# One decoder layer on one core: early fetches moved, the maxima's rows sent in one transfer by ScalarE, three projections shifted

## Chip, cores and metric

One core of one Trainium2 chip. The metric is the device time of one execution in microseconds, the median of three runs. Engines are named as in the profile: PE (TensorE matmul), PEld (its weight loads), DVE (VectorE), ACT (ScalarE), POOL (GpSimd), SP (SyncE, which only issues transfers here). "ACTq" and "SPq" are the instruction queues of ACT and SP: a transfer that ACT issues takes time on ACTq, in which the next activation can't be handed out.

## The reference

Eight sequences of 256 tokens with 256 features go through three layers, each followed by a residual and a layer norm:

```python
# 1. self-attention, 16 heads of 16, each query sees the 64 keys up to itself
qkv = x @ Wqkv.T + bqkv
scores = einsum('bhid,bhjd->bhij', q, k) / sqrt(16)
probs = softmax(where(mask, scores, -inf))
x = layernorm(x + (probs @ v) @ Wo.T + bo)
# 2. attention to a context of 256 tokens, relu on q, k, v, causal mask, q added, inner layer norm
# 3. mixture of 8 experts, 2 per token, at most 160 tokens per expert and group
```

## The kernel before

A **unit** is one attention layer of one sequence. There are 16, in a fixed order (`UNITS`): number 0 to 3 are the self-attention of sequences 0 to 3 (s0 to s3), 4 is the context attention of sequence 0 (c0), 5 is s4, then c1, s5, c2, s6, c3, s7 and c4 to c7. After them the experts run in 16 passes.

A unit goes through these steps, named as in the code:

- `QS`, `KS`, `VS` (context units: `QC`, `KC`, `VC`): the projections on PE, with features (or tokens) on partitions. For `QS` and `KS` PE reads the sequence's transposed input `xT` (the loads x0, x1, x2, x3 fill its places, x3 the third place of `cT`).
- `SQ`, `SK` (`SC`, `CK`): DVE or POOL splits the float32 result into three bf16 parts, and SP copies the parts into a **stack** in `arena`, six transfers of 128 KB for q and six for k: a head's stacked parts lie on 96 partitions, so that one matmul gives a float32-like product. There are four stacks (`PAIRS`).
- `N`, 12 jobs: the scores with queries on partitions; DVE takes the row maxima (`negm`).
- `MP`, `MT`: DVE splits the negated maxima into three bf16 parts, PE transposes them, ACT copies the 48 x 256 result to `mT`. Then the **rows of the maxima** are sent from `mT` into partitions 96, 97 and 98 of the q stack, under a constant one in the k stack, so that the next matmul subtracts the maxima. For units 0 to 2 (`ROWS_BY_ACT = 3`) ACT issues these transfers, from unit 3 on SP does.
- `T`, 12 jobs: the scores again, with keys on partitions and 99 rows, so the maxima are already off; ACT takes the exponential to `probs`. The first job waits for all rows of the maxima (`m_rows`).
- `PV` (4), `YA`, `YB`, then for a self-attention unit `Y2`, `WO`, `R3`, `L3` (output projection, residual, layer norm).

The order is written out by hand. Each step has a slot (`in_order`, PLAN), the steps are sorted by slot, and each engine walks the same list and does its part of each step. A unit is 12 slots long and starts at slot `first_slot(k)`. `SOONER` moves `T` and what follows it forward for units 0 to 2. Because an engine does its steps strictly in this order, a step that waits holds up all that stands behind it on its engine, transfers to be issued included.

Transfers are issued by SP (stacks, next `xT` and `cT` loads: `LX`, `LC`, and the rows of the maxima from unit 3) and by ACT (`LD`: the loads of `LOADS`, that is x1, x2, x3, V's weights `wv`, the bias and scale `rows`, output weights `wo`, the context weights `ck`, `cq`, `cv`, contexts c0 and c1, the router's `wr`; `XL`: the residual's input `xres`; `clear`, the zeroing of the experts' table, 650 KB in each of four transfers, at the step `XB` of units s4 to s7). `XB` on POOL adds a bias to `xres` and waits for its transfer.

Of the kernel before, what the change touches and what calls it, by code (L numbers as in the profile page):

```python
# [56 lines left out]
LOADS = ((-20, "x1"), (-16, "one_s"), (-4, "one_c"), (-3, "x2"), (-2.9, "wv"), (-2.8, "rows"), (11.84, "x3"), (16, "wo"), (20.5, "ck"), (21, "c0"),  # L57
         (26, "cq"), (40, "c1"), (41, "cv"), (50, "wr"))
# [3 lines left out]
SOONER = {0: 6.05, 1: 4, 2: 2}  # L62
ROWS_BY_ACT = 3
# [26 lines left out]
def in_order():  # L90
# [7 lines left out]
    for k, (layer, b) in enumerate(UNITS):  # L98
        n0 = first_slot(k)
        sooner = SOONER.get(k, 0)  # L100
        if layer == "s":
            for later, earlier in X_BEFORE.items():
                if earlier == b:
                    add(n0 + (14.6 if b == 0 else 9.6), "LX", UNIT_OF["s", later])
            if b == 3:
                add(n0 + 9.7, "LC", UNIT_OF["c", 2])
            add(n0 + (14 if b == 0 else 8), "XL", k)
            for at, name in ((-12.4, "QS"), (-12.35, "SQ"), (-12.3, "KS"), (-12.2, "SK")) if b == 2 else ((-19, "QS"), (-18, "SQ"), (-17.5, "KS"), (-16.5, "SK")):
                add(n0 + at, name, k)
            for at, name in ((11.85 if b == 0 else 8.5, "VS"), (20, "XB"), (34 - sooner, "Y2"), (35 - sooner, "WO"), (36 - sooner, "R3"), (36.8 - sooner, "L3")):  # L110
                add(n0 + at, name, k)
# [77 lines left out]
def attention_and_experts(nc: bass.Bass, a, out):  # L189
    with ExitStack() as ctx:  # L190
# [171 lines left out]

        def walk(handlers):
# [13 lines left out]
        def _(sp):  # L377
# [35 lines left out]
            def MT(k, n, layer, b):  # L413
# [3 lines left out]
                for i in range(MR):  # L417
                    sp.dma_start(stack["q", k % PAIRS][KR + i:KR + i + 1, :, :], mT[i * H:(i + 1) * H, k % 2, :])\
                        .then_inc(m_rows[k % 2], 16)
# [44 lines left out]
        def _(pe):  # L464
# [100 lines left out]
            def T_(k, j, layer, b):  # L565
                q, ks = stack["q", k % PAIRS], stack["k", k % PAIRS]
                if j == 0:
                    pe.wait_ge(m_rows[k % 2], 16 * MR * (k // 2 + 1))
                    if k < PAIRS:
                        pe.wait_ge(ones_in[k], 16)  # L570
# [128 lines left out]
        def _(act):  # L699
# [47 lines left out]
            def MT(k, n, layer, b):  # L747
                bank = computed(act, "MT", k)
                wait(act, m_rows[k % 2], 16 * MR * (k // 2))
                nc.scalar.activation(mT[:, k % 2, :], bank[0:MR * H, :].bitcast(BF16)[:, 0:T], ACT.Copy).then_inc(released("MT", k), 1)  # L750
                if k < ROWS_BY_ACT:
                    emptied(act, "MT", k)
                    for i in range(MR):
                        nc.scalar.dma_start(stack["q", k % PAIRS][KR + i:KR + i + 1, :, :], mT[i * H:(i + 1) * H, k % 2, :])\
                            .then_inc(m_rows[k % 2], 16)
# [45 lines left out]
            def LD(i, n, layer, b):  # L801

                what = LOADS[i][1]
                if what in ("x1", "x2", "x3"):
                    to = int(what[1])
                    if to == 2:
                        act.wait_ge(stacked["k"][0], SIDE)
# [17 lines left out]
            def XL(k, n, layer, b):  # L825
                nc.scalar.dma_start(xres[:, b * QT:(b + 1) * QT, 0:D], x_v[:, b * QT:(b + 1) * QT, :]).then_inc(xres_in[b], 16)
# [496 lines left out]
```

## Time and profile before

| | us |
|---|---|
| median of 3 runs | 625.91 |
| lowest, highest | 622.7, 629.24 |
| the profiled execution: time | 624.59 |
| the profiled execution: span, first to last instruction | 622.8 |
| PE busy in the span | 520.7 (84%) |
| DVE, ACT, POOL busy | 338.3, 218.9, 146.8 |
| mean granted TensorE clock | 0.941 of full speed |

The span is cut into stages by the places where PE stands still early on; a row of a wait says how long an engine stood before an instruction and which event ended that. A transfer is seen by its issue on ACTq or SPq and by the time from there to its landing. Clock 1.0 is 2.4 GHz, 0.5 is 1.2 GHz.

### The profile page before, as it was taken

The numbers are of one execution on the slowest core, as the hardware profiler recorded it, in microseconds if no ns is written. First come the engines' busy times: TensorE is split into PE (matmuls) and PEld (weight loads), VectorE is DVE, ScalarE is ACT, GpSimd is POOL, SyncE is SP. The second block draws the span as 40 slices with busy tenths as digits, with TensorE's granted clock in tenths as the row PEclk, the third lists the DMA queues.
The fourth block names the chain that finished last, engine by engine and source line by source line (L and its number), as shares of the span: only waits on it lengthen the run. The fifth ranks groups of instructions, "written<-read, shape, count | busy, mean of one in ns | idle before, by whom it ended". The sixth has DMA issues, their size and how long they took to land. (4 is left out here: it accounts for less than half of the span.)

```text
span 622.8 us, 12856 instructions
## 1 busy us (share of the span) xinstructions
PE 520.7 (84%) x5092; PEld 404.9 (65%) x5092; DVE 338.3 (54%) x952; ACT 218.9 (35%) x491; POOL 146.8 (24%) x160
## 2 busy tenths in 40 slices
PE   5179487959989989989999879799798999999960
PEld 4047265737666667767767656477587888888850
DVE  3547343746677877877677967684263202232114
ACT  2004125234445544544554625453521111232103
POOL 4000003002103004004104166000123755132330
PEclk9669779989999999999999989799999999999995
DMA  2999935693595585585449556345666634888214
GB/s 87 118 145 140 161 62 87 116 106 43 78 136 97 76 132 99 85 120 101 96 54 157 79 109 189 52 162 196 224 233 228 202 52 76 247 300 244 23 20 137
DMA packets 58840, 78.97 MB, mean 127 GB/s; under 512 B 9454, under 2 KB 52077, under 8 KB 55708
## 3 DMA queue, kind: packets, MB, share of 16 engines
q1 hardware_dynamic: 42236, 39.57, 41.1%
q10 hardware_dynamic: 10400, 33.29, 16.9%
q0 software_dynamic: 6144, 5.29, 5.3%
q8 instruction: 40, 0.66, 0.5%
q14 instruction: 20, 0.16, 0.1%
HBM read 40.32 MB, written 13.74 MB: 87 GB/s over the span
## 5 line engine op out<-in xcount | busy, mean ns | idle before, releaser
L956 DVE TENSOR_REDUCE negm<-nat 128x4 f32<-128x512 f32 (+2 forms) x192 | 120.0, 641 | 88.7 <-PE nat L532 86.5
L769 ACT ACTIVATE probs<-byk 128x512 f32<-128x512 f32 (+1 forms) x192 | 105.8, 562 | 116.0 <-PE byk L532 114.3
L532 PE MATMUL nat<-arena 96*128 96x128 bf16 (+2 forms) x512 | 73.8, 248 | 0.0
L532 PE MATMUL byk<-arena 99*128 99x128 bf16 (+2 forms) x512 | 71.8, 242 | 0.0
L532 PEld LDWEIGHTS nat<-arena 96*128 96x128 bf16 x512 | 46.9, 102 | 16.3 <-issue 3.2
L532 PEld LDWEIGHTS byk<-arena 99*128 99x128 bf16 x512 | 45.7, 99 | 18.1 <-issue 1.1
L1212 POOL TENSOR_TENSOR resk<-fk,parts_k 128x512 f32<-128x512 f32 x8 | 9.3, 1158 | 182.3 <-ACT fk L708 125.8
L528 PE MATMUL nat<-window_q,identb 128*128 128x384 bf16 (+1 forms) x96 | 35.9, 374 | 18.8 <-DMA arena<-parts_k 13.7
L528 PE MATMUL byk<-window_k,identb 128*128 128x384 bf16 (+1 forms) x96 | 34.2, 356 | 18.1 <-DMA arena<-mT 17.7
L670 PE MATMUL work<-yn_T,arena 128*128 128x160 f32 x256 | 40.1, 305 | 2.4 <-DVE r_s L1123 2.4
L670 PE MATMUL work<-woT,arena 128*128 128x160 f32 x256 | 39.8, 304 | 0.0
L528 PE MATMUL nat<-causal_q,identb 128*128 128x256 bf16 (+1 forms) x96 | 30.3, 315 | 10.2 <-DVE negm L956 5.6
L670 PEld LDWEIGHTS work<-yn_T,arena 128*128 128x128 f32 x256 | 35.6, 190 | 3.4 <-DVE r_s L1123 2.6
L478 PE MATMUL work<-xT,ws 128*128 128x256 f32 x112 | 30.9, 433 | 6.9 <-DMA xT<-in_x_T 6.9
L670 PEld LDWEIGHTS work<-woT,arena 128*128 128x128 f32 x256 | 35.5, 190 | 0.9
L1252 POOL DMA_INDIRECT expert_x<-xres,put x32 | 31.9, 995 | 12.6 <-issue 7.8
L528 PE MATMUL byk<-causal_k,identb 128*128 128x256 bf16 (+1 forms) x96 | 30.2, 315 | 0.8 <-ACT probs L769 0.7
L478 PEld LDWEIGHTS work<-xT,ws 128*128 128x128 f32 x112 | 23.9, 220 | 10.9 <-issue 5.8
L684 PE MATMUL work<-arena,ws 128*128 128x256 f32 x128 | 29.1, 380 | 0.7 <-ACT ws L859 0.7
L1221 POOL TENSOR_TENSOR xres<-xres,rows 128x512 f32<-128x512 f32 x8 | 10.2, 1269 | 82.1 <-DMA xres<-in_x 82.1
L684 PE MATMUL work<-arena,xT 128*128 128x256 f32 x128 | 29.1, 380 | 0.0
L596 PE MATMUL pv<-probs,v_c 128*32 128x128 f32 (+1 forms) x512 | 28.1, 338 | 0.7 <-ACT probs L769 0.7
(189 smaller groups left out, 895.3 us busy)
## 6 DMA issues: line engine op xcount, KB each, us to landing
arena<-parts_q SPq DMA_DIRECT2D x96, 128.0 KB, 5.1
arena<-parts_k SPq DMA_DIRECT2D x96, 128.0 KB, 5.4
arena<-in_ffn_wi ACTq DMA_DIRECT2D x12, 1024.0 KB, 5.5
arena<-in_ffn_wo ACTq DMA_DIRECT2D x12, 1024.0 KB, 8.4
expert_x<-ranked ACTq DMA_DIRECT2D x4, 650.0 KB, 4.9
v_s<-expert_x SPq DMA_DIRECT2D x20, 130.0 KB
xres<-in_x ACTq DMA_DIRECT2D x8, 256.0 KB, 5.5
token_y<-xres SPq DMA_DIRECT2D x8, 256.0 KB, 5.0
```

The source lines that it names most:

```text
L478: last = nc.tensor.matmul(bank[:, m * T:(m + 1) * T], w[:, c, m0 + m * P:m0 + (m + 1) * P], tokens[:, c, :], start=(c == 0), stop=(c == C ...
L528: nc.tensor.matmul(bank[:, 0:heads * w].rearrange("p (h t) -> p h t", t=w)[:, :, at:at + mw], identb[:, :], mask[:, :, :].broadcast_to([P, ...
L532: last = nc.tensor.matmul(bank[:, i * w:(i + 1) * w], lhsT, rhs, start=False, stop=(i == heads - 1), skip_group_check=True)
L596: last = nc.tensor.matmul(pv[32 * j:32 * j + 32, o + cols[0]:o + cols[1]], vone[layer][:, b % 2, kt, 4 * g + j, :], probs[:, g % 2, j, src ...
L670: mm = nc.tensor.matmul(bank[:, i * CAP:(i + 1) * CAP], wi[e % WSLOTS][:, c, f * P:(f + 1) * P], xeT[x % 2][:, c, :], start=(c == 0), stop ...
L684: nc.tensor.matmul(bank[:, 0:D], hT[x % 2][:, f, 0:P], wo[e % WSLOTS][:, f, :], start=(f == 0), stop=(f == FC - 1))
L769: nc.scalar.activation(dst, src, ACT.Exp, scale=0.25).then_inc(exp_ready, 1)
L956: V.tensor_reduce(dst, src, AX, ALU.max, negate=True).then_inc(nat_free[job % 2], 1)
L1212: link(g_.tensor_tensor(resk[:, :, :], fk[:, :, :], p[0], ALU.subtract))
L1221: g_.tensor_tensor(x_b, x_b, bo.unsqueeze(1).broadcast_to([P, QT, D]), ALU.add).then_inc(xb_ready, 1)
L1252: pool.indirect_dma_start(out=x_dram, out_offset=bass.IndirectOffsetOnAxis(ap=put[:, col:col + 1], axis=0), in_=xres[:, tile, :], in_offse ...
```

## The change

- The loads x2, `wv` and `rows` stand right behind x1 and wait for the landing of x0 (x2 waited for the k stack of unit 0 before).
- The rows of the maxima go in one transfer of three partitions instead of three of one each; ACT issues it for units 0 to 11, SP for 12 to 15.
- `XL` and the loads x3, `wo`, `ck`, `c0`, `cq`, `c1`, `cv`, `wr` stand right behind the `MT` step of units 0 to 3 (`XL` of every later unit too); `clear` is issued just before `XL` of its unit instead of at `XB`.
- `QS` and `KS` of unit 2 stand a little earlier: `QS` now before `MT` of unit 0. `VS` of unit 0 and the load x4 (`LX`) stand 2.1 and 1 slots later.
- `SOONER` of units 0 and 1 is smaller, so that their `T`, `PV`, `YA` to `L3` stand 0.95 and 0.6 slots later.
- The two memsets of `vone` (`one_s`, `one_c`) stand behind the splits of unit 1 on DVE.

```diff
-LOADS = ((-20, "x1"), (-16, "one_s"), (-4, "one_c"), (-3, "x2"), (-2.9, "wv"), (-2.8, "rows"), (11.84, "x3"), (16, "wo"), (20.5, "ck"), (21, "c0"),
-         (26, "cq"), (40, "c1"), (41, "cv"), (50, "wr"))
+LOADS = ((-20, "x1"), (-19.9, "x2"), (-19.8, "wv"), (-19.7, "rows"), (-3, "one_s"), (-2, "one_c"), (11.52, "x3"), (11.58, "wo"),
+         (24.7, "ck"), (24.75, "c0"), (24.8, "cq"), (38.3, "c1"), (38.4, "cv"), (50.1, "wr"))
-SOONER = {0: 6.05, 1: 4, 2: 2}
-ROWS_BY_ACT = 3
+SOONER = {0: 5.1, 1: 3.4, 2: 2}
+ROWS_BY_ACT = 12
...
-                    add(n0 + (14.6 if b == 0 else 9.6), "LX", UNIT_OF["s", later])
+                            add(n0 + (15.6 if b == 0 else 9.6), "LX", UNIT_OF["s", later])
-            add(n0 + (14 if b == 0 else 8), "XL", k)
-            for at, name in ((-12.4, "QS"), (-12.35, "SQ"), (-12.3, "KS"), (-12.2, "SK")) if b == 2 else ((-19, "QS"), (-18, "SQ"), (-17.5, "KS"), (-16.5, "SK")):
+            add(n0 + {0: 11.56, 1: 12.65, 2: 13.25}.get(b, 14.05), "XL", k)
+            for at, name in ((-12.9, "QS"), (-12.45, "SQ"), (-12.4, "KS"), (-12.3, "SK")) if b == 2 else ((-19, "QS"), (-18, "SQ"), (-17.5, "KS"), (-16.5, "SK")):
-            for at, name in ((11.85 if b == 0 else 8.5, "VS"), (20, "XB"), (34 - sooner, "Y2"), (35 - sooner, "WO"), (36 - sooner, "R3"), (36.8 - sooner, "L3")):
+            for at, name in ((13.95 if b == 0 else 8.5, "VS"), (20, "XB"), (34 - sooner, "Y2"), (35 - sooner, "WO"), (36 - sooner, "R3"), (36.8 - sooner, "L3")):
...
             def MT(k, n, layer, b):
                 if k < ROWS_BY_ACT:
                     return
                 emptied(sp, "MT", k)
-                for i in range(MR):
-                    sp.dma_start(stack["q", k % PAIRS][KR + i:KR + i + 1, :, :], mT[i * H:(i + 1) * H, k % 2, :])\
-                        .then_inc(m_rows[k % 2], 16)
+                sp.dma_start(stack["q", k % PAIRS][KR:KR + MR, :, :], rows_of_maxima(k)).then_inc(m_rows[k % 2], 16)
...
+        def rows_of_maxima(k):
+            return mT[0:MR * H, k % 2, :]
...
             def T_(k, j, layer, b):
-                    pe.wait_ge(m_rows[k % 2], 16 * MR * (k // 2 + 1))
+                    pe.wait_ge(m_rows[k % 2], 16 * (k // 2 + 1))
...
             def LD(i, n, layer, b):
                     if to == 2:
-                        act.wait_ge(stacked["k"][0], SIDE)
+                        act.wait_ge(x_in[0], 16)
...
             def XL(k, n, layer, b):
+                clear(k, n, layer, b)
```

Around the first rows of maxima, PE's order (unit in brackets) changes from `N`(0) last job, `MT`(0), `QS`(2), `KS`(2), `VS`(0), `T`(0) first job, `N`(1) first job to `N`(0) last job, `QS`(2), `MT`(0), `KS`(2), `N`(1) first job, `T`(0) first job, `N`(1), `T`(0), `VS`(0). Before `T`(1) PE now also does the third job of `N`(2).

## Rows read from the trace of the kernel before

**Rows 1.** Busy time by stage: PE, PEld, DVE, ACT, POOL, then PEclk, DMA share, GB/s.

```profile
69.86:80.38 10.52, 0.01 (x2) 0.01 (x1) 0.00 (x0) 0.60 (x1) 1.26 (x1) 0.55 1.13 163
139.14:435.00 295.86, 267.98 (x2526) 198.66 (x2527) 212.30 (x569) 138.84 (x312) 64.58 (x60) 0.98 0.61 108
```

**Rows 2.** Waits of PE over the span: total us, times, longest.

```profile
PE byk L528 <- DMA arena<-mT: 17.7, 4, 10.5
```

**Rows 3.** Timeline, 28 to 50 us: start, us, instruction, idle before it.

```profile
28.50 0.59 PE L528 MATMUL nat<-window_q,identb 128*128 128x512 bf16 x1 [13.72 <-DMA arena<-parts_k]
...
39.85 0.28 PE L561 MATMUL work<-identb,mp 128*128 128x128 bf16 x2 [1.61 <-DVE mp L967]
40.18 0.38 ACT L750 ACTIVATE mT<-work 48x256 bf16<-48x256 bf16 x1 [24.52 <-PE work L561]
40.58 1.85 ACTq L754 DMA_DIRECT2D arena<-mT  x3
41.27 6.56 PE L478 MATMUL work<-xT,ws 128*128 128x256 f32 x16 [1.13 <-DMA xT<-in_x_T]
45.14 0.84 ACT L708 ACTIVATE parts_q<-work,bias 128x256 bf16<-128x256 f32 x2 [4.59 <-PE work L478]
47.66 1.89 PE L485 MATMUL work<-ws,xT 128*128 128x256 f32 x8
47.98 0.34 ACTq L808 DMA_DIRECT2D cT<-in_x_T  x1
49.39 0.33 PE L528 MATMUL byk<-window_k,identb 128*128 128x384 bf16 x1
```

**Rows 4.** Transfers issued 28.3 to 30.2 us: KB each, us from issue to landing.

```profile
rows<-in_rows ACTq DMA_DIRECT2D x1, 640.0 KB, 16.4
...
ws<-in_w_s_v ACTq DMA_DIRECT2D x1, 256.0 KB, 14.8
```

**Rows 5.** Busy time in three stretches of 3 us, columns as in the first group.

```profile
6.00:9.00 3.00, 3.00 (x8) 2.37 (x9) 0.00 (x0) 0.00 (x0) 2.22 (x18) 1.00 0.00 0
24.00:27.00 3.00, 0.00 (x0) 0.00 (x0) 0.00 (x0) 0.00 (x0) 0.00 (x0) 0.50 1.17 119
45.00:48.00 3.00, 3.00 (x11) 2.45 (x10) 1.86 (x4) 0.91 (x3) 0.00 (x0) 0.66 0.04 8
```

**Rows 6.** Timeline around the first T of unit 1.

```profile
68.57 0.29 PE L561 MATMUL work<-identb,mp 128*128 128x128 bf16 x2 [1.16 <-DVE mp L967]
69.30 2.11 ACTq L754 DMA_DIRECT2D arena<-mT  x3
80.38 0.50 PE L528 MATMUL byk<-window_k,identb 128*128 128x384 bf16 x1 [10.51 <-DMA arena<-mT]
```

**Rows 7.** Context 0, issued on ACT at 64.41 us, to its landing.

```profile
cT<-in_ctx_T ACTq DMA_DIRECT2D x1, 256.0 KB, 11.5
```

**Rows 8.** Transfers of the maxima's rows issued 101 to 103.2 us.

```profile
arena<-mT ACTq DMA_DIRECT2D x3, 8.0 KB, 5.6
```

**Rows 9.** PE's timeline at the first T of units 2 and 3.

```profile
108.00 0.34 PE L528 MATMUL byk<-window_k,identb 128*128 128x384 bf16 x1 [2.16 <-DMA arena<-mT]
...
139.14 0.50 PE L528 MATMUL byk<-window_k,identb 128*128 128x384 bf16 x1 [4.86 <-DMA arena<-mT]
```

**Rows 10.** Transfer of the router's weights, issued at 130.25 us on ACT.

```profile
wr<-in_w_router ACTq DMA_DIRECT2D x1, 8.0 KB, 5.8
```

**Rows 11.** Transfers of the maxima's rows over the span: landing, and their issues on SP.

```profile
L418 SPq DMA_DIRECT2D arena<-mT x39: 547/589/639, 132.5 to 420.0; - x39
...
DMA to landing us min/median/max: 1.8/1.9/5.9
```

**Rows 12.** Waits of ACT, 45 to 435 us: total us, times, longest.

```profile
ACT probs L769 <- PE byk L532: 112.3, 72, 9.2
...
ACT x_T L744 <- issue: 2.1, 1, 2.1
```

**Rows 13.** Waits of the queue of SP over the span.

```profile
SPq L418 <- ACT mT L750: 109.8, 12, 15.3
```

More of the change, by code:

```diff
@@ L748, in MT @@
                 bank = computed(act, "MT", k)
-                wait(act, m_rows[k % 2], 16 * MR * (k // 2))
+                wait(act, m_rows[k % 2], 16 * (k // 2))
                 nc.scalar.activation(mT[:, k % 2, :], bank[0:MR * H, :].bitcast(BF16)[:, 0:T], ACT.Copy).then_inc(released("MT", k), 1)
@@ L752, in MT @@
                     emptied(act, "MT", k)
-                    for i in range(MR):
-                        nc.scalar.dma_start(stack["q", k % PAIRS][KR + i:KR + i + 1, :, :], mT[i * H:(i + 1) * H, k % 2, :])\
-                            .then_inc(m_rows[k % 2], 16)
+                    nc.scalar.dma_start(stack["q", k % PAIRS][KR:KR + MR, :, :], rows_of_maxima(k)).then_inc(m_rows[k % 2], 16)
             def T_(k, j, layer, b):
@@ L876, in _ @@
             walk({"QS": QS, "KS": KS, "KC": KC, "QC": QC, "XC": copy_out("XC", x1_T), "Y2": copy_out("Y2", yn_T, "WO"),
-                  "XR": copy_out("XR", x2_T, "RT"), "MT": MT, "T": T_, "PV": PV, "R1": R1, "R2": R2, "R3": R3, "GC": GC, "XB": clear, "XL": XL, "LD": LD, "WL": WL,
+                  "XR": copy_out("XR", x2_T, "RT"), "MT": MT, "T": T_, "PV": PV, "R1": R1, "R2": R2, "R3": R3, "GC": GC, "XL": XL, "LD": LD, "WL": WL,
                   "XT": XT, "H0": hidden("H0", range(0, 3)), "H2": hidden("H2", range(6, 8)), "FR": FR, "FN": FN})
```

## The prediction

> **What bounds the kernel now.** I read the stages first. From 139 us on PE works 268 of 296 us [rows 1], so the later part is a chain of PE work in a fixed order, and it starts as early as the early part lets it. There PE has one hole of 10.5 us, 69.86 to 80.38, with nothing on any other engine either, while the DMA share is at its top [rows 1]. The list of PE's waits names the holes of this kind: waits of the first `T` of a unit for the rows of the maxima, 17.7 us in four, the longest 10.5 [rows 2]. Three of them are to be seen, at units 1, 2 and 3: 10.51, 2.16 and 4.86 us [rows 6, 9]. The fourth is what is left, about 0.2. So after unit 3 there is nothing to win from these rows.
>
> Next, why the rows are late. By themselves they land 1.9 us after their issue [rows 11]. Unit 2's took 5.6 us [rows 8] although no other transfer of ACT was before them, and an 8 KB load that ACT issued at 130.25 us took 5.8 [rows 10]; both were issued while SP was sending a stack. So a small transfer lands about when everything issued before it, from either queue, has landed. Stacks move at 119 GB/s [rows 5], that is 131,072 B / 119 = 1.10 us for each of 12 transfers, 13.2 us a unit. Loads are faster: `wv` landed at 28.75 + 14.8 = 43.55 us and the 640 KB `rows` at 29.47 + 16.4 = 45.87 [rows 4], 2.3 us for 655,360 B, so 0.94 us for a 256 KB load. The DMA engines have nothing to do from 6 to 9 us and almost nothing from 45 to 48 (shares 0.00 and 0.04), and are saturated in between (1.17) and again up to 80 us [rows 1, 5]. The second idle gap is there because `QS`(2) starts only at 41.27 us, after waiting for x2, and runs slowly (16 matmuls in 6.56 us, against 8 in 1.89 at 47.66), so that the next stacks can't be issued before 48 us [rows 3].
>
> **The change, part by part.** *x2, `wv`, `rows` early.* ACT waits for x0, on which PE's first matmuls wait too, and has nothing else to do until PE's first result; the 1,152 KB take some 0.94 x 4.5 = 4.2 us plus a landing of 1.9, in the gap that begins at 6 us. Unit 0's stack lands just before `N`(0) begins at 28.50 [rows 3], so its 13.2 us of transfers begin at about 28.5 - 13.2 - 1.9 = 13.4, and this costs nothing; if the gap were too short, 1 us. The memsets moved on DVE lie in front of nothing that waits.
>
> *`QS`(2) before `MT`(0).* PE ended its last `N` at 39.85 - 1.61 = 38.24 us. With x2 there it goes on at once, without the waits of 1.61 and 1.13 us and at full clock: `QS`(2) to 40.15, `MT`(0) 0.3, `KS`(2) to 42.35, first `N`(1) 0.8 to 43.2 (unit 1's stack, no longer mixed with loads, lands 13.2 us after unit 0's, at 41.7). ACT takes `QS`(2)'s two activations (0.84, to 41.2), copies `mT` (0.38) and issues the rows for 1.85 / 3 = 0.62 us [rows 3], at 41.65. They land 1.9 us later [rows 11], plus what the new shape costs: one transfer of 48 pieces of 512 B to three partitions, which the trace doesn't have. Below, it costs nothing; above, as long as a stack transfer of 256 such pieces, 1.10 us. No row is nearer to one end, so I take 0.5. `T`(0) starts at about 44.1 instead of 49.39. `VS`(0), 1.9 us, then still has to come, and 0.8 of `N`(1) is already done, so the gain here is 5.3 - 1.1 = 4.2 us.
>
> The Trainium skill has a rule against the new shape: DMA: Bandwidth & Descriptors, section on why a DMA increments its semaphore by 16, says that a transfer is spread over the largest number of engines up to 16 that divides the slowest dimension of both sides. For 3 partitions from 48 that is three engines, 16 pieces each, and the price would be the upper end, 1.10; no run here shows which engines a transfer uses. By it the sum below is 3 x 0.6 = 1.8 us smaller at most.
>
> *Unit 1.* After the gap the DMA engines start again with x3, issued at 47.98 [rows 3] and now at about 42.3 (behind the rows), and are busy until unit 1's rows have landed at 80.38. That start is 5.7 us earlier. Of what was issued before these rows, three 256 KB loads (`xres`(1), `ck`, c0) now stand behind them: 3 x 0.94 = 2.8 us. That c0 took 11.5 us [rows 7] shows how full the engines were. So the rows are there at 80.38 - 5.7 - 2.8 + 0.5 = 72.4 us. PE reaches `T`(1) at about 67.2: `MT`(1) at 68.57 [rows 6] less 4.2, then two `N` jobs and a `PV`. The wait remains, with about 5 us, and DMA sets the time: 8.0 us earlier, and one `N` job (0.8) more done. **8.8 us** up to here; the 4.2 are part of that and not a second gain. Bounds: rows as late as the start of the DMA work alone gives, 5.7 + 0.8 = 6.5, and no wait left, 80.38 - 67.2 + 0.8 = 14.0.
>
> *Unit 2.* Three issues end 2 us after the copy; one goes where the first went, at 101.13, and lands 5.6 us later [rows 8], 107.2 with 0.5 for the shape, against 108.0 [rows 9]. With the other load issues of ACT now behind it: **1.0 us**, between 0 and 2.2 (the whole wait).
>
> *Unit 3.* The rows were issued by SP behind a context load from 132.5 us on [rows 11]; ACT can issue them right after the copy, at 130.65. The router's load beside it took 5.8 us [rows 10]: 136.4 + 0.5 = 136.9 against 139.14. **2.2 us**, between 1.6 and 4.9.
>
> *Units 4 to 11.* Nothing waits for the rows there. ACT now waits for the end of its copy (0.38) and issues (0.6), then `XL` and, in s4 to s7, a `clear`, all ahead of the next exponential. ACT stood 112 us waiting for PE before exponentials [rows 12], and PE asks for an exponential only two jobs later, so I charge **-0.5 us** for all eight. Above: three issues once held ACT for 2.1 us [rows 12] and PE for 1.3 of these; eight times that is 10. SP loses a step at which it stood 109.8 us [rows 13]; behind it stand stack transfers whose parts come later anyway, so nothing is won. A slot is about 296 us / 144 = 2.1 us (12 units [rows 1]). `XL` 6 slots later still lands before `XB`, 6 slots on; were it late, POOL would hold `CK` behind it. `clear` moves 12 us forward, into a stretch before the next context unit's stack. 0 for both.
>
> **Sum**: 8.8 + 1.0 + 2.2 - 0.5 = 11.5 us, from 624.59 to 613.1. The profiled execution lies 1.3 us below the median of the three runs, well within their spread of 6.5; I forecast **613**. The later stages move as they are, for no step there is tied to a time.
>
> **Rivals.** *The rows overtake the stacks* (602). If a transfer at the head of ACT's own queue didn't wait for SP's earlier ones, the three waits would go: PE reaches `T`(1) at 67.2 instead of 72.4 (5.2 more), and `T`(2) and `T`(3) 1.2 and 2.6 sooner than I have them; with the clock no longer falling to 0.55 in the hole [rows 1] and half of some 4 us of slow work after it saved, 11 us more. Against it stand the 5.6 and 5.8 us [rows 8, 10]; for it, that the order inside the backlog before unit 1's rows can't be read from these rows. The Trainium skill speaks for it: DMA: Bandwidth & Descriptors, section on queues, rings and completion order, says that each DMA engine alternates between the queues with work, a packet at a time. By that rule a single small transfer would pass a backlog; both rows disagree.
>
> *Only part comes through* (620). The new shape costs its 1.1 us or more and goes last in the backlog, so that unit 1's rows are 5.4 us earlier (with the job, 6.2), unit 2 wins nothing, unit 3 0.7 and ACT takes 2: 5 us. For it: SP's backlog before these rows is unit 3's whole stack.
>
> *ACT's new work is on the path* (629). In units 4 to 11 copy, drain, issue and `XL` hold the exponential, and the second `T` job after it waits. At 2 us a unit, 16 us would be lost against 12 gained. It decides from 1.5 us a unit. Against it: the slack of two jobs, about 3 us.
>
> **How the numbers follow.** My forecast 0.57, with 606 to 619 as its own range from the bounds above; overtaking 0.15; part 0.20; ACT 0.08. A range of 603 to 621 leaves out the last, half of the second and little else. About 1%, 6.3 us, is what a measurement of this kernel can tell from no change. Faster by over 1% is under 619.7: 0.57, 0.15 and a third of the part: 0.79. Within 1% is the rest of the part and a little of ACT's: 0.15. Slower: 0.06.
>
> **What would show it.** Right: the DMA engines busy from about 7 us on, no wait at `QS`(2), `T`(0) at about 44, the second DMA gap shorter, a wait of about 5 us before `T`(1), which starts at 72 to 73, under 1.5 us at unit 2 and some 2.5 at unit 3, and every later stage of the same length. Wrong: a first stack later than 28.5 us, rows landing much sooner than the stacks issued before them, or new waits of PE for exponentials in units 4 to 11.

## The result, and the profile after

The changed kernel takes 622.94 us (median of 20 runs, 619.12 to 626.44), the kernel before 625.53 (20 runs beside them). The ratio is 0.9953, with a 95% interval of 0.9932 to 0.9975: 2.6 to 3 us were won, where 11.5 were forecast. The profiled execution of after took 623.53, its span is 621.8 at a mean granted clock of 0.946; that of before was 1.1 us longer, so the two traces can be laid side by side.

First, where the time was won and lost again. `MT`, two short PE matmuls, comes once a unit and is a good milepost. Its starts, from PE's timeline (unit 5 is s4, unit 11 is s7, the last self-attention and the last unit whose rows ACT issues; unit 12 is c4):

| us | before | after | won so far |
|---|---|---|---|
| `MT`(1) | 68.57 | 62.69 | 5.9 |
| `MT`(2) | 100.37 | 94.05 | 6.3 |
| `MT`(3) | 129.92 | 127.86 | 2.1 |
| `MT`(4) | 160.23 | 154.49 | 5.7 |
| `MT`(5) | 185.09 | 181.02 | 4.1 |
| `MT`(12) | 343.54 | 342.02 | 1.5 |
| end of the span | 622.8 | 621.8 | 1.0 |

So 6.3 us were won by 94 us, 4.3 lost between units 2 and 3, 3.7 won, 1.7 lost, and 2.6 lost in units 5 to 11. These are two single executions: others of the same code reach `MT`(2) up to 4 us sooner, as the experiments show.

Stretches of after, with the columns of [rows 1]: the first idle gap [rows 5], the hole before `T`(1) [rows 1], the stretch from `MT`(2) to `MT`(3), 3 us in it, and `MT`(5) to `MT`(12); under them the last one as it was before.

```profile
6.00:9.00 3.00, 3.00 (x8) 2.37 (x9) 0.00 (x0) 0.00 (x0) 2.22 (x18) 1.00 0.73 224
64.73:73.84 9.11, 0.00 (x1) 0.01 (x1) 0.00 (x0) 0.60 (x1) 0.00 (x0) 0.58 1.14 169
94.00:127.90 33.90, 25.10 (x190) 18.61 (x188) 19.14 (x43) 12.13 (x27) 2.94 (x2) 0.90 0.68 98
109.00:112.00 3.00, 3.00 (x12) 2.30 (x11) 0.56 (x1) 1.09 (x2) 0.00 (x0) 0.50 1.18 122
181.00:342.00 161.00, 149.30 (x1414) 110.17 (x1411) 120.19 (x301) 79.14 (x182) 33.05 (x28) 1.00 0.64 101
```

```profile
185.10:343.50 158.40, 149.18 (x1413) 110.06 (x1410) 119.87 (x301) 79.21 (x182) 33.05 (x28) 1.00 0.65 102
```

The gap at 6 us is filled (DMA share 0.73, it was 0.00). The hole is still there with the DMA engines saturated, 1.4 us shorter. In the third row PE is busy 25.1 of 33.9 us. In the last PE's busy time is what it was before while the stretch is 2.6 us longer: PE waits more.

PE's waits over the span of after, as in [rows 2] (total us, times, longest):

```profile
PE byk L530 <- DMA arena<-mT: 12.7, 4, 9.1
PE work L474 <- DVEq L1001: 7.6, 5, 3.6
PE byk L530 <- ACT probs L769: 3.5, 6, 1.1
```

The rows of the maxima cost 12.7 us instead of 17.7. The other two, the wait for DVE's result before a transpose and the wait for exponentials, grew. Before they were:

```profile
PE work L472 <- DVEq L1000: 5.1, 5, 2.5
PE byk L528 <- ACT probs L769: 1.1, 3, 0.4
```

The early loads of after, issued 5 to 8 us (KB, us to landing), which were 14.8 and 16.4 [rows 4]:

```profile
rows<-in_rows ACTq DMA_DIRECT2D x1, 640.0 KB, 4.8
xT<-in_x_T ACTq DMA_DIRECT2D x1, 256.0 KB, 2.6
ws<-in_w_s_v ACTq DMA_DIRECT2D x1, 256.0 KB, 3.3
```

And after's timeline (start, us, instruction, idle before it), in five pieces:

```profile
28.52 0.58 PE L530 MATMUL nat<-window_q,identb 128*128 128x512 bf16 x1 [12.70 <-DMA arena<-parts_k]
...
36.92 1.92 PE L480 MATMUL work<-xT,ws 128*128 128x256 f32 x8
...
40.06 1.36 ACTq L755 DMA_DIRECT2D arena<-mT  x1
...
44.27 0.34 PE L530 MATMUL byk<-window_k,identb 128*128 128x384 bf16 x1 [1.33 <-DMA arena<-mT]
...
59.73 4.90 SPq L403 DMA_DIRECT2D arena<-parts_k  x6
...
63.42 0.74 ACTq L755 DMA_DIRECT2D arena<-mT  x1
...
73.84 0.50 PE L530 MATMUL byk<-window_k,identb 128*128 128x384 bf16 x1 [9.11 <-DMA arena<-mT]
...
95.56 0.47 ACTq L827 DMA_DIRECT2D xres<-in_x  x1
...
101.33 0.34 PE L530 MATMUL byk<-window_k,identb 128*128 128x384 bf16 x1 [0.84 <-DMA arena<-mT]
...
102.42 1.27 POOL L1222 TENSOR_TENSOR xres<-xres,rows 128x512 f32<-128x512 f32 x1 [11.08 <-DMA xres<-in_x]
...
102.67 1.57 DVE L927 TENSOR_TENSOR resq<-fq,parts_q 128x512 f32<-128x512 f32 x1
...
103.65 1.71 POOL L1228 TENSOR_TENSOR x<-x,rows 128x512 f32<-128x512 f32 x1
...
104.28 1.37 DVE L928 CAST parts_q<-resq 128x512 bf16<-128x512 f32 x1
105.68 0.69 DVE L929 TENSOR_TENSOR parts_q<-resq,parts_q 128x512 bf16<-128x512 f32 x1
...
108.19 1.11 PE L474 MATMUL work<-ident,ynat_s 128*128 128x128 f32 x4 [3.61 <-DVEq L1001]
...
135.08 0.34 PE L530 MATMUL byk<-window_k,identb 128*128 128x384 bf16 x1 [1.39 <-DMA arena<-mT]
...
322.08 0.73 ACTq L755 DMA_DIRECT2D arena<-mT  x1
...
322.85 0.45 ACTq L844 DMA_DIRECT2D expert_x<-ranked  x1
323.33 0.54 ACTq L827 DMA_DIRECT2D xres<-in_x  x1
...
324.62 0.39 PE L530 MATMUL byk<-causal_k,identb 128*128 128x512 bf16 x1 [1.14 <-ACT probs L769]
```

The first piece answers to [rows 3]: the first `N` starts where it did, `QS`(2) runs at 36.92 without a wait and at full clock, `T`(0) starts at 44.27 instead of 49.39. The second answers to [rows 6]: the rows are issued at 63.42 and have landed at 73.84, 10.4 us later; most of SP's six transfers of unit 3's k stack, begun at 59.73, stand ahead of them. The fourth and the line at 101.33 answer to [rows 9]: 2.16 and 4.86 us of waiting have become 0.84 and 1.39.

The third piece is new. `xres`(2), issued at 95.56, lands at 102.4. POOL, which had waited 11 us for it, does `XB`(2) (L1222) and right behind it `XA`(c0) (L1228), and at the same time DVE does the split `SC`(c0). DVE's two instructions take 1.57 and 1.37 us; the fastest of the eight of each line take 0.68 and 0.43. DVE is 1.8 us late, `YB` and its transpose `Y2`(1) on PE wait 3.61 us for it, and PE, having stood still, works at half clock (0.50 from 109 to 112 us). In the trace of before, `xres`(2) was issued at 93.23 and there after 2.7 us, and POOL's two additions were long over when DVE split:

```profile
97.61 1.27 POOL L1221 TENSOR_TENSOR xres<-xres,rows 128x512 f32<-128x512 f32 x1
...
101.56 1.27 POOL L1227 TENSOR_TENSOR x<-x,rows 128x512 f32<-128x512 f32 x1 [2.69 <-PE work L472]
...
110.55 0.68 DVE L926 TENSOR_TENSOR resq<-fq,parts_q 128x512 f32<-128x512 f32 x1
```

The last piece is the longest wait for exponentials between `MT`(5) and `MT`(12), in s7: in the units s4 to s7 ACT issues the rows, `clear` and `XL` in a row, 1.72 us, and here the exponential behind them is late by 1.14 us for PE. In s4 it is 0.87 us. Three short waits before the router's matmuls (L637), 0.7 us together, are new as well.

### The profile page after: what moved, and what is told of

Same layout as the page of the kernel before. It is cut to its first block and busy times, and to the rows that moved or that the text cites. A ratio compares the mean times of both kernels' runs of the same rounds, so it can differ in the third digit from the quotient of the medians.

```text
span 621.8 us, 12823 instructions
## 1 busy us (share of the span) xinstructions
PE 521.4 (84%) x5092; PEld 404.6 (65%) x5092; DVE 339.1 (55%) x952; ACT 219.7 (35%) x491; POOL 147.3 (24%) x160
## 2 busy tenths in 40 slices
DMA packets 58119, 78.96 MB, mean 127 GB/s; under 512 B 8734, under 2 KB 51357, under 8 KB 54988
## 3 DMA queue, kind: packets, MB, share of 16 engines
q10 hardware_dynamic: 10724, 33.51, 16.4%
## 5 line engine op out<-in xcount | busy, mean ns | idle before, releaser
L534 PEld LDWEIGHTS nat<-arena 96*128 96x128 bf16 x512 | 46.6, 101 | 16.4 <-issue 2.5
L530 PE MATMUL nat<-window_q,identb 128*128 128x384 bf16 (+1 forms) x96 | 35.0, 365 | 18.8 <-DMA arena<-parts_k 12.7
L530 PE MATMUL byk<-window_k,identb 128*128 128x384 bf16 (+1 forms) x96 | 34.3, 357 | 13.4 <-DMA arena<-mT 12.7
L1222 POOL TENSOR_TENSOR xres<-xres,rows 128x512 f32<-128x512 f32 x8 | 10.2, 1270 | 107.5 <-DMA xres<-in_x 107.5
L710 ACT ACTIVATE parts_q<-work,bias 128x256 bf16<-128x256 f32 x32 | 13.4, 472 | 48.9 <-PE work L480 48.9
L686 PE MATMUL work<-arena,ws 128*128 128x256 f32 x128 | 29.1, 380 | 0.7 <-ACT ws L860 0.7
L686 PE MATMUL work<-arena,xT 128*128 128x256 f32 x128 | 29.1, 380 | 0.0
```

What stands on the lines that cost most here:

```text
L530: nc.tensor.matmul(bank[:, 0:heads * w].rearrange("p (h t) -> p h t", t=w)[:, :, at:at + mw], identb[:, :], mask[:, :, :].broadcast_to([P, ...
L534: last = nc.tensor.matmul(bank[:, i * w:(i + 1) * w], lhsT, rhs, start=False, stop=(i == heads - 1), skip_group_check=True)
L686: nc.tensor.matmul(bank[:, 0:D], hT[x % 2][:, f, 0:P], wo[e % WSLOTS][:, f, :], start=(f == 0), stop=(f == FC - 1))
L710: last = nc.scalar.activation(dst[:, m, :], bank[:, m * T:(m + 1) * T], func, bias=bias[:, first + m:first + m + 1])
L1222: g_.tensor_tensor(x_b, x_b, bo.unsqueeze(1).broadcast_to([P, QT, D]), ALU.add).then_inc(xb_ready, 1)
```

## The experiments

In all of them the ratio is to the kernel before, with its 95% interval; "profiled" is the span of the one profiled execution. The runs of one kernel spread by some 4 us to either side, and the profiled one can lie anywhere in that. Line numbers are those of each kernel.

**1. `XL` of unit 2 back at its old slot.** After, with

```diff
-            add(n0 + {0: 11.56, 1: 12.65, 2: 13.25}.get(b, 14.05), "XL", k)
+            add(n0 + {0: 11.56, 1: 12.65, 2: 8}.get(b, 14.05), "XL", k)
```

> The changed kernel with the residual input of unit 2 (XL) back at its old slot 8, ahead of the rows of the maxima. Theory 1 (the gain of the first two units is given back between the maxima of unit 2 and unit 3, because this late transfer lets POOL's two additions run just while DVE splits the query of context 0): the two slowed DVE operations fall from 1.57 and 1.37 us to 0.69 and 0.43, PE's wait for the output transposes of unit 1 falls from 3.6 to under 1.5 us, MT of unit 3 starts 2 to 5 us earlier than 127.86, and the time is 2 to 4 us below the changed kernel, about 619 to 621. Rival (the clock or the later order of T of unit 1 takes the gain): DVE's operations get faster but MT of unit 3 stays within 1 us of 127.86 and the time within 1 us of the changed kernel's 622.9.

617.42 us (6 runs), 0.9858 (0.9811 to 0.9905): 5.5 us faster than after, and the two intervals don't meet. Its timeline:

```profile
89.32 1.27 POOL L1222 TENSOR_TENSOR xres<-xres,rows 128x512 f32<-128x512 f32 x1
...
100.71 0.68 DVE L927 TENSOR_TENSOR resq<-fq,parts_q 128x512 f32<-128x512 f32 x1
```

POOL's addition is long over when DVE splits, DVE's instruction takes 0.68 us, PE's wait at `Y2`(1) falls from 3.61 to 1.77, and `MT`(2) to `MT`(3) takes 30.8 us instead of 33.8. The wait stays above the 1.5 us that were expected, and the gain in the total is larger. (The profiled execution was the slowest of the six, 621.46 us.) But this edit moves a transfer too; the next one doesn't.

**2. The additions on POOL held back.** After, with everything in its place but a wait of POOL at `XB`(2) for DVE's split of c0:

```diff
+                if b == 2:
+                    pool.wait_ge(split["q"], UNIT_OF["c", 0] + 1)
```

> The changed kernel, only that POOL waits for the end of DVE's split of context 0's q before it adds the bias to the residual of unit 2; nothing is fetched or issued earlier. Theory 1 (POOL's additions slow DVE's operations): the two DVE operations take 0.68 and 0.43 us, the wait for the transposes falls from 3.6 to about 2 us, MT of unit 3 starts about 2 us earlier after MT of unit 2 than 33.8 us, and the time falls by 1.5 to 4 us. Rival (the late transfer itself, or its place in the queue of ACT, costs the time): the operations get faster but the distance stays within 0.7 us and the time within 1 us of 622.9.

617.54 us (6 runs), 0.9868 (0.9826 to 0.9911); profiled 615.4.

```profile
102.66 0.68 DVE L927 TENSOR_TENSOR resq<-fq,parts_q 128x512 f32<-128x512 f32 x1
103.37 0.43 DVE L928 CAST parts_q<-resq 128x512 bf16<-128x512 f32 x1
...
104.67 1.26 POOL L1224 TENSOR_TENSOR xres<-xres,rows 128x512 f32<-128x512 f32 x1 [14.09 <-DVE parts_q L929]
...
106.34 0.66 PE L474 MATMUL work<-ident,ynat_s 128*128 128x128 f32 x4 [1.77 <-DVEq L1001]
```

With the transfer as late as in after, and POOL's two additions even 2 us later, nearly the whole loss of this stretch is gone: DVE takes 0.68 and 0.43 us, `MT`(2) to `MT`(3) 29.9, before 29.6. Nothing but POOL's wait differs from after, and ACT's issues ahead of `QC`(c0) make PE wait 1.88 us here and 1.85 there. So it is the overlap of POOL and DVE that costs in the profile of after. That not every execution has this overlap is seen in the next experiment.

**3. The rows by SP from unit 4 on.** After, with

```diff
-ROWS_BY_ACT = 12
+ROWS_BY_ACT = 4
```

> The changed kernel with the rows of the maxima issued by SP again from unit 4 on (ROWS_BY_ACT = 4), in one transfer. Theory (ACT's issue in units 4 to 11 holds up exponentials, which costs PE some 2 us): PE's waits for exponentials between 181 and 345 us fall from 2.3 us to about 0.3, the distance from MT of unit 5 to MT of unit 12 falls from 161.0 by about 2 us to some 159, and the time is about 1.5 to 2.5 us below 622.9. Rival (ACT has slack and the drips come from the clock or from the zeroing transfers): the distance stays within 0.5 us of 161.0 and the time is the same.

621.97 us (12 runs), 0.9925 (0.9894 to 0.9955). From 181.3 to 340.1 us PE waits 0.3 us for exponentials, in after 2.3; the stretch `MT`(5) to `MT`(12) is 158.7 us, in after 161.0 and before 158.4. The stage is as the theory has it, and the total can't be told from after's. In this profile the rest of the span, from `MT`(12) on, is 282.1 us against 279.8 in after, with a mean clock of 0.86 from 456 to 480 us where after has 1.00.

The profile shows one thing more. Up to unit 4 this kernel is the one of after, and `XL`(2) is as late. But here one issue of ACT, `cv`, took 1.98 us (0.45 in after), its copy for `QC`(c0) came late, and PE waited 3.41 us for it and did `QC`(c0) at half clock (0.50):

```profile
95.40 1.98 ACTq L813 DMA_DIRECT2D wv_c<-in_w_c_v  x1
...
98.13 3.75 PE L480 MATMUL work<-x_T,wq_c 128*128 128x256 f32 x8 [3.41 <-issue]
...
102.44 1.27 POOL L1228 TENSOR_TENSOR x<-x,rows 128x512 f32<-128x512 f32 x1
...
104.89 0.68 DVE L927 TENSOR_TENSOR resq<-fq,parts_q 128x512 f32<-128x512 f32 x1
```

So POOL was done when DVE split; there is no overlap, and `MT`(2) to `MT`(3) still takes 32.6 us. The profile of experiment 5 is alike: 4.38 us of waiting before `QC`(c0), no overlap, 33.7 us. After and experiment 4 have the overlap. The issues that the change put behind the rows of unit 2 thus cost in this stretch in two ways, and an execution shows one or the other.

**4. c1 and `cv` later.** After, with

```diff
-         (24.7, "ck"), (24.75, "c0"), (24.8, "cq"), (38.3, "c1"), (38.4, "cv"), (50.1, "wr"))
+         (24.7, "ck"), (24.75, "c0"), (24.8, "cq"), (40, "c1"), (41, "cv"), (50.1, "wr"))
```

> The changed kernel with the loads c1 and cv back behind the query projection of context 0 (slots 40 and 41). Theory (the issues of these two hold ACT's copy that this projection waits for): PE's wait of 1.85 us before it falls by about 0.9 us, but T of unit 2 waits for its rows anyway until about 101.3, so the time changes by under 1 us, at 622 to 623. Rival (PE's order passes the time on): 1 us or more off the total.

621.36 us (12 runs), 0.9938 (0.9904 to 0.9972), not to be told from after. PE's wait before `QC`(c0) goes from 1.85 to 1.29 us, but DVE's two instructions still take 1.50 and 1.38 us and `Y2`(1) still waits 3.54. With the overlap still there, moving these two loads wins nothing; what it would win without the overlap was not run.

**5. Three transfers again, all by ACT.** After, with the rows as three transfers in both handlers (ACT's shown):

```diff
-                    nc.scalar.dma_start(stack["q", k % PAIRS][KR:KR + MR, :, :], rows_of_maxima(k)).then_inc(m_rows[k % 2], 16)
+                    for i in range(MR):
+                        nc.scalar.dma_start(stack["q", k % PAIRS][KR + i:KR + i + 1, :, :], mT[i * H:(i + 1) * H, k % 2, :])\
+                            .then_inc(m_rows[k % 2], 16)
```

> The changed kernel with the rows of the maxima in three transfers of one partition each, as before the change, everything else as changed. Theory (the shape is worth little: one issue of 0.75 us against three of 0.6, and a landing that is set by the stacks issued before): T of units 0 to 3 starts within 1 us later than in the changed kernel, ACT loses about 1.2 us a unit in the issue, and the time is 1 to 4 us above 622.9. Rival (three partitions in one transfer land later than one by one, by up to 1.1 us): T of unit 0 starts earlier than 44.27 or the same, and the time is the same or lower.

640.78 us (6 runs), 1.0231 (1.0182 to 1.0281): 17.8 us slower than after, 2.3% slower than before, far beyond the 1 to 4 expected. Its timeline in unit 5:

```profile
186.22 1.81 ACTq L758 DMA_DIRECT2D arena<-mT  x3
188.07 0.59 ACTq L848 DMA_DIRECT2D expert_x<-ranked  x1
188.69 0.54 ACTq L831 DMA_DIRECT2D xres<-in_x  x1
...
189.99 0.39 PE L532 MATMUL byk<-causal_k,identb 128*128 128x512 bf16 x1 [2.07 <-ACT probs L773]
```

ACT is held for 3.0 us instead of 1.72 and PE waits 2.07. `MT`(5) to `MT`(12) takes 173.9 us: 12.9 more than after, 1.8 a unit. PE waits 8.4 us for exponentials in that stretch, 6.1 more than in after, and 3.9 before the router's matmuls, 3.2 more; the rest is slower matmuls (PE busy 152.85 us at a clock of 0.98). `T`(0), `T`(1) and `T`(3) start at 45.33, 75.52 and 136.73, 1.1 to 1.7 us later than in after, so the rival, by which one transfer lands later than three, is not seen. So a single transfer is what makes it bearable to have ACT issue it.

**6. 1 and 3 together.**

> The changed kernel with both repairs: the residual input of unit 2 at its old slot, and the rows of the maxima by SP from unit 4 on. Theory (two separate leaks: the stretch between the maxima of units 2 and 3, and ACT's issues in units 4 to 11): the distance from MT of unit 2 to MT of unit 3 is about 31 us or less (33.8 in the changed kernel), that from MT of unit 5 to MT of unit 12 about 158.8 (161.0), and the time is 614 to 617. Rival (the two overlap, or the second is worth nothing in the total): 617 to 619, as with the first repair alone.

618.48 us (6 runs), 0.9878 (0.9834 to 0.9923). The stretches are `MT`(2) to `MT`(3) 29.1 and `MT`(5) to `MT`(12) 158.9, both as wanted; the total is no lower than that of experiment 1. The 2 us of the later stretch have so far not shown in a total; as in experiment 3, the profile takes longer from `MT`(12) on (282.4 us), at a clock of 0.86 from 456 to 480 us.

**7. The early loads alone.** Before, with x2, `wv`, `rows` behind x1, x2's wait for x0, the memsets late and `QS`, `KS` of unit 2 earlier:

```diff
-LOADS = ((-20, "x1"), (-16, "one_s"), (-4, "one_c"), (-3, "x2"), (-2.9, "wv"), (-2.8, "rows"), (11.84, "x3"), (16, "wo"), (20.5, "ck"), (21, "c0"),
+LOADS = ((-20, "x1"), (-19.9, "x2"), (-19.8, "wv"), (-19.7, "rows"), (-3, "one_s"), (-2, "one_c"), (11.84, "x3"), (16, "wo"), (20.5, "ck"), (21, "c0"),
...
-            for at, name in ((-12.4, "QS"), (-12.35, "SQ"), (-12.3, "KS"), (-12.2, "SK")) if b == 2 else ((-19, "QS"), (-18, "SQ"), (-17.5, "KS"), (-16.5, "SK")):
+            for at, name in ((-12.9, "QS"), (-12.45, "SQ"), (-12.4, "KS"), (-12.3, "SK")) if b == 2 else ((-19, "QS"), (-18, "SQ"), (-17.5, "KS"), (-16.5, "SK")):
...
-                        act.wait_ge(stacked["k"][0], SIDE)
+                        act.wait_ge(x_in[0], 16)
```

> The kernel before with one part of the change: x2, V's weights and rows loaded in the first gap, and the projections of unit 2 ahead of the transposed maxima of unit 0; the rows of the maxima, the other loads and the slots of T stay as before. Theory (the step of the sum: the DMA engines start 5 to 6 us earlier on the stacks of unit 2): T of unit 0 starts at about 44, T of unit 1 at about 75 instead of 80.38, and the time is 4 to 6 us under the kernel before, 619 to 621. Rival (the later stretches give it back here too): within 2 us of the kernel before.

621.91 us (12 runs), 0.9926 (0.9889 to 0.9964). By the totals this part alone wins as much as the whole change. In its profile (624.71 us, 2.8 above its median) `T`(0) starts at 45.93, but `T`(1) only at 78.96, after a wait of 10.68: the rows are there 1.4 us sooner than before, not 5. The DMA engines start again some 3 us sooner, and the same transfers take longer.

**8. One transfer alone.** Before, with the rows in one transfer, by the same engines (ACT's part shown):

```diff
-                    for i in range(MR):
-                        nc.scalar.dma_start(stack["q", k % PAIRS][KR + i:KR + i + 1, :, :], mT[i * H:(i + 1) * H, k % 2, :])\
-                            .then_inc(m_rows[k % 2], 16)
+                    nc.scalar.dma_start(stack["q", k % PAIRS][KR:KR + MR, :, :], mT[0:MR * H, k % 2, :]).then_inc(m_rows[k % 2], 16)
```

> The kernel before with one part of the change: the rows of the maxima in one transfer of three partitions, issued by the same engines as before. Theory (the landing is set by the stacks issued before, and one issue ends 1.2 us sooner): T of units 1 to 3 starts up to 1.3 us sooner each, and the time is 1 to 3 us under the kernel before. Rival (the new shape lands later, by up to 1.1 us, and takes back what the shorter issue gives): the same as before.

628.44 us (12 runs), 1.0028 (0.9993 to 1.0063): nothing won. In its profile the issue takes 0.73 us instead of 2.11, and yet `T`(1), `T`(2) and `T`(3) start at 81.64, 109.47 and 141.37, 1.3, 1.5 and 2.2 us later than before:

```profile
81.64 0.50 PE L526 MATMUL byk<-window_k,identb 128*128 128x384 bf16 x1 [12.22 <-DMA arena<-mT]
```

In a backlog the rows land when what is ahead of them has landed; how soon their own issue ends doesn't matter there. Whether the shape itself adds something is not told apart from the spread of the runs.

**9. The other fetches behind the rows, alone.** Before, with `XL` of units 0 and 1, `wo`, `ck`, c0, `cq` behind the rows:

```diff
-LOADS = ((-20, "x1"), (-16, "one_s"), (-4, "one_c"), (-3, "x2"), (-2.9, "wv"), (-2.8, "rows"), (11.84, "x3"), (16, "wo"), (20.5, "ck"), (21, "c0"),
-         (26, "cq"), (40, "c1"), (41, "cv"), (50, "wr"))
+LOADS = ((-20, "x1"), (-16, "one_s"), (-4, "one_c"), (-3, "x2"), (-2.9, "wv"), (-2.8, "rows"), (11.84, "x3"), (11.841, "wo"), (24.7, "ck"), (24.75, "c0"),
+         (24.8, "cq"), (40, "c1"), (41, "cv"), (50, "wr"))
...
-            add(n0 + (14 if b == 0 else 8), "XL", k)
+            add(n0 + {0: 11.842, 1: 12.65}.get(b, 8), "XL", k)
```

> The kernel before with one part of the change: the residual inputs of units 0 and 1 and the loads wo, ck, c0 and cq behind the rows of the maxima of their unit; x2, V's weights, rows, the rows' three transfers and the residual input of unit 2 as before. Theory (the step of the sum: three 256 KB loads of 0.94 us no longer ahead of unit 1's rows): T of unit 1 starts at about 77.6 instead of 80.38, and the time is 2 to 3 us under the kernel before, 622 to 624. Rival (those loads are not what the rows wait for, the stacks are): T of unit 1 stays within 1 us of 80.4 and the time is the same.

626.32 us (12 runs), 1.0029 (1.0001 to 1.0057). In its profile `T`(1) starts at 76.81, 3.6 us sooner, as three loads of 0.94 us and some more would have it; but that profile (622.23 us) was its fastest run, and the median shows no gain; the interval lies just above 1.

**10. Unit 3's k stack behind the rows of unit 1.** Experiment 1, with `KS` and `SK` of unit 3 behind `MT`(1):

```diff
-            for at, name in ((-12.9, "QS"), (-12.45, "SQ"), (-12.4, "KS"), (-12.3, "SK")) if b == 2 else ((-19, "QS"), (-18, "SQ"), (-17.5, "KS"), (-16.5, "SK")):
+            for at, name in ((-12.9, "QS"), (-12.45, "SQ"), (-12.4, "KS"), (-12.3, "SK")) if b == 2 else ((-19, "QS"), (-18, "SQ"), (-11.38, "KS"), (-11.37, "SK")) if b == 3 else ((-19, "QS"), (-18, "SQ"), (-17.5, "KS"), (-16.5, "SK")):
```

> The changed kernel with the residual input of unit 2 at its old slot (as in e1) and, new, the k projection and k stack of unit 3 moved behind the maxima of unit 1, so that its six transfers are issued after the rows of unit 1. Theory (a small transfer lands when everything issued before it has landed, so the six transfers of 1.05 us ahead of the rows are the wait): the wait of T of unit 1 falls by about 6 us, T of unit 1 starts at 66 to 69 instead of 71.8 in e1, and the time is 612 to 615. Rival (the rows share the engines with what is issued after them too, or the stack is then late at unit 3): the wait stays above 4 us or a new one of several us stands at the first N of unit 3, and the time is that of e1, 616 to 619.

612.46 us (609.85 to 617.84, 6 runs), 0.9809 (0.9763 to 0.9855), faster than after by 10.5 us.

```profile
61.17 0.74 ACTq L755 DMA_DIRECT2D arena<-mT  x1
...
65.62 4.02 SPq L403 DMA_DIRECT2D arena<-parts_k  x6
66.35 0.10 PEld L530 LDWEIGHTS byk<-window_k,identb 128*128 128x128 bf16 x1 [2.77 <-DMA arena<-mT]
66.35 0.50 PE L530 MATMUL byk<-window_k,identb 128*128 128x384 bf16 x1 [2.50 <-DMA arena<-mT]
```

The six transfers are issued at 65.62 instead of 59.73, the rows land 5.2 us after their issue instead of 10.4, and the hole is 2.5 us instead of 9.1. Unit 3 doesn't wait for its later stack. This version beats both kernels.

**11. The same, with the rows by SP from unit 4 on.** Experiment 10 with `ROWS_BY_ACT = 4`.

> As v1, and the rows of the maxima by SP again from unit 4 on. Theory (ACT's issue in units 4 to 11 costs 2.2 us in the trace, whether or not the total shows it): MT of unit 5 to MT of unit 12 takes 158.5 us instead of 161, and the time is 1 to 3 us under v1, 610 to 613. Rival (the total doesn't follow): the distance is 158.5 and the time is within 1 us of v1.

615.8 us (6 runs), 0.9845 (0.9811 to 0.9878); `MT`(5) to `MT`(12) 158.9. As in experiment 6 the stage is shorter and the total isn't lower. This profile is 5.3 us behind that of experiment 10 as early as `MT`(3) (119.86 against 114.56), where the two kernels don't differ yet: single executions differ by more than the 2 us that were looked for.

**12. `clear` back at `XB`.** Experiment 10, with

```diff
             def XL(k, n, layer, b):
-                clear(k, n, layer, b)
                 nc.scalar.dma_start(xres[:, b * QT:(b + 1) * QT, 0:D], x_v[:, b * QT:(b + 1) * QT, :]).then_inc(xres_in[b], 16)
...
-                  "XR": copy_out("XR", x2_T, "RT"), "MT": MT, "T": T_, "PV": PV, "R1": R1, "R2": R2, "R3": R3, "GC": GC, "XL": XL, "LD": LD, "WL": WL,
+                  "XR": copy_out("XR", x2_T, "RT"), "MT": MT, "T": T_, "PV": PV, "R1": R1, "R2": R2, "R3": R3, "GC": GC, "XB": clear, "XL": XL, "LD": LD, "WL": WL,
```

> The version with XL(2) at its old slot and unit 3's k stack behind the maxima, with one part of the change undone besides: the zeroing of the table (clear) goes back from XL to XB, in units s4 to s7. Seen so far: in units 4 to 11 PE waits for exponentials only in units where ACT issues the rows, clear and XL one after the other (0.73 + 0.45 + 0.54 = 1.72 us), with 0.87 and 1.14 us, and not where it issues the rows alone. Theory 1: the heap of three issues is the cost, not the rows' issue by itself. With rows and XL alone (1.27 us) these waits fall from 2.3 us to 0.3 to 0.8 in all, the stretch from MT(5) to MT(12) falls from 161.0 to 158.9 to 159.6, and the time is 1.5 to 2 us below 612.5, which a ratio with an interval of some 0.4% can hardly show: the waits and the stretch decide. Theory 2: any transfer that ACT issues behind the copy of mT costs; the waits stay at 1.5 us or more and the stretch at 160.5 or more. Theory 3: clear at its later place meets the next context unit's stack (its 650 KB in front of stack transfers), and PE gets a new wait for a stack or rows of 1 us or more there.

612.3 us (609.34 to 618.43, 6 runs), 0.9782 (0.9733 to 0.9832). The waits of PE in its stretch `MT`(5) to `MT`(12), and the stretch:

```profile
PE byk L530 <- ACT probs L769: 1.2, 3, 0.6
```

```profile
171.43:331.40 159.97, 149.28 (x1414) 110.16 (x1411) 120.31 (x301) 79.14 (x182) 32.78 (x28) 1.00 0.64 101
```

The waits fall from 2.3 us, in after and in experiment 10, to 1.2, and the stretch from 161.0 to 160.0: half of the loss, less than theory 1 said and more than theory 2. PE waits for no stack and no rows in that stretch, with `clear` at either place, so theory 3 is out. The total is that of experiment 10.

## Why the prediction was wrong

The first half of it held in the main. The loads in the first gap cost nothing: first `N` at 28.52. `T`(0) was forecast at 44.1 and came at 44.27, and that was luck: `QS`(2) began 1.3 us sooner than in the working, so the rows were issued at 40.06 instead of 41.65, but `T`(0) came 4.2 us behind their issue instead of 2.4. Unit 1 was to bring 8.8 us; it brought 6.3 in this profile (`MT`(2) at 94.05), and 7.1, 7.6 and 10.1 in those of experiments 2, 3 and 4, which are the same kernel up to there (`MT`(2) at 93.30, 92.79 and 90.23). The wait before `T`(1) was 9.1 instead of 5 us, as PE came 2.5 us sooner than forecast and the rows 1.4 later; in those three it was 8.2, 6.2 and 5.3. Units 2 and 3 were to wait under 1.5 and some 2.5 us and waited 0.84 and 1.39.

**The step that failed** is the last sentence of the sum, "the later stages move as they are", and with it "0 for both" for the moved `XL`. I asked whether `XL` 6 slots later still lands before `XB` and looked only at who waits for POOL. I didn't ask what POOL's two additions would then run beside. In front of the moved `xres`(2) the DMA engines were saturated, it took 6.8 us instead of 2.7, and that put the additions on DVE's split. In this profile `MT`(2) to `MT`(3) became 4.3 us longer although 1.3 of the wait at `T`(2) were won there. Experiment 2 shows the overlap to be the cause in it, and 1 and 2 give back 5.5 and 5.4 us of the median.

The same sentence let the other issues of ACT that now follow the rows of unit 2 cost nothing, and they don't: before `QC`(c0) PE waited 1.3 us in the kernel before, 1.85 in after, and 3.41 and 4.38 in the profiles of experiments 3 and 5, which lose 2.7 and 3.8 us in this stretch against experiment 2 without any overlap. So the stretch came out longer in all four profiles in which `XL`(2) is late and POOL goes on at once. How often an execution has the overlap, and how much of the 5.4 us is its own, stays open.

In the rows of the overlap (the third piece above) the two engines take turns. POOL's first addition holds from 102.42 to 103.69; DVE's instruction, begun at 102.67, ends 0.55 us after that; POOL's second, begun at 103.65, ends at 105.36, 1.12 us after DVE's end; DVE's cast ends 0.29 us after that. Each time the later one ends about its own usual duration (0.68, 1.27, 0.43) after the earlier one's end. The Trainium skill has the rule: SBUF — State Buffer, section "Who interferes with whom", says that a DVE instruction with two SBUF inputs, or in a two-port mode, and a GpSimd instruction that reads SBUF hold a shared port pair in turn, the later one blocked until the other ends. This trace agrees, with its four durations.

**The term that was mis-sized** is "-0.5 us for all eight": units 5 to 11 lost 2.6 us. One issue takes 0.73 us, not 0.6, and, what I missed, the three moved issues (rows, `clear`, `XL`) follow one another in units s4 to s7, 1.72 us together. By experiments 3 and 12 both matter, the rows' issue and the heap. My upper end of 10 us, for three issues a unit, was too low too: experiment 5 measured 12.9.

The remaining 1.7 us, between `MT`(4) and `MT`(5), go with a fall of the granted clock to half at about 169 to 172 us (0.57 from 168.49 to 172.49), behind 4 us in which PE worked 1.75. Nine of the fourteen profiles have this fall, and the stretch takes 26.5 us in them; those of before and of experiments 1, 2, 7 and 9 do the same work without it, in 24.9. I have no cause for it. So 1.7 us of what the profiles of experiments 1 and 2 are ahead of after come from here and not from the overlap.

The sum with what was measured in this profile: 6.32 (unit 1) - 4.26 (overlap, less the gain at `T`(2)) + 3.68 (`T`(3) and a shorter way to `MT`(4)) - 1.67 (clock) - 2.55 (ACT) - 0.52 (the end) = 1.00 us of span. With the overlap prevented, at 617.5 us in experiments 1 and 2, the change wins 8 of the 11.5 us. ACT's 2.1 above its term would be most of what is then missing, but that isn't shown: experiment 6, without them, is no faster.

**The rivals.** *Overtaking* is out: after's rows took 10.4 us behind stacks that another queue had issued, and 5.2 us when the last six of these stood behind them. The Trainium skill, DMA: Bandwidth & Descriptors, section on queues, rings and completion order, says that each DMA engine takes turns between the queues with work, a packet at a time. If that were all that counts, the rows would have passed the other queue's backlog; these two figures disagree. *Only part* came nearest in time, and what it named for itself, unit 3's stack ahead of the rows, was true (experiment 10). But the reason that it gave, the price of the new shape, is not what took the gain: experiments 1 and 2 keep the shape, and in experiment 5 three transfers landed no sooner. *ACT's work on the path* stands at a sixth of its price (2.6 us of 16); experiment 5 shows that it decides as the rival said: at 1.8 us a unit, over its 1.5, the kernel is slower than before.

What stays open: whether the 2 us of experiments 3, 6, 11 and 12, plain in the stage, are in the medians at all, whose spread is larger (in the profiles of 3 and 6 a slower clock from 456 us on took them back, in 11 and 12 the stages up to `MT`(3) were slower than in 10); and why the parts alone (experiments 7 to 9) win 4, nothing and nothing, so that what each is worth depends on the others.

## What to carry to other kernels

When a transfer is moved, follow it to the instruction that waits for it and ask which instruction of another engine that one will then run beside; two engines that were busy in turn may now collide, and no queue or semaphore in the plan says so. To bring a small transfer forward in a backlog, move what is issued ahead of it, from every queue, rather than make it shorter or issue it sooner. One profile shows one execution: the overlap was in two of four profiles with the same moved transfer, so a cause found in one is to be looked for in others before its price is given. Costs of issues on a busy engine are to be added up per place, not per kind: three that follow one another can be late where each alone is hidden.

## What was unexpected of the hardware

POOL's and DVE's elementwise instructions on SBUF slowed each other without any idle time in the trace: DVE 0.68 to 1.57 us and 0.43 to 1.37, POOL 1.27 to 1.71 (in the profile of experiment 4 1.50, 1.38 and 1.72). It shows only as a longer duration of an instruction, so it is to be looked for in the minimum and maximum of a group. And the time that a queue takes for one issue isn't constant: on ACTq the first issue of the 24 KB transfer took 1.36 us in all ten profiles that have it, with a DMA share of 0.19 beside it in after, and each later one 0.73 to 0.78; one of 256 KB took 0.33 to 2.03 us, with DMA shares of 1.14 (1.98 us) and 0.18 (1.38 us, experiment 7) beside long ones. So a busy DMA isn't what all the long ones have in common.
